# First token block of an FFN: normalised on GpSimd and transposed in fp32 ahead of its scale, in place of quantised rows transposed in bf16

**Profile.** One profiled execution on the slowest core, in us unless ns is written; L12 is line 12 of the kernel. 1 busy time (PEld: TensorE's weight loads), 2 busy tenths in 40 slices (PEclk: granted clock), 3 DMA queues, 4 the chain that ended last, 5 costly groups with the idle time before them and its releaser, 6 DMA issues.

```text
span 387.4 us, 5934 instructions
## 1 busy us (share of the span) xinstructions
PE 367.0 (95%) x2105; PEld 217.1 (56%) x2128; DVE 312.6 (81%) x592; ACT 263.0 (68%) x482; POOL 112.3 (29%) x174
## 2 busy tenths in 40 slices
PE   6989959999999897999999999999999999999995
PEld 4766838877886793454535545545444444444442
DVE  3479679999998868999999998978598686687653
ACT  1578756899886754889859896887999996600000
POOL 2645646878786690069000000000000000000000
PEclk9999969999999999999999999999999999999999
DMA  7999957977311561667739740000599999921123
GB/s 224 334 393 357 386 173 239 305 219 217 111 39 72 171 211 56 271 272 322 294 144 379 299 191 2 1 0 29 220 374 415 426 419 425 323 113 54 54 110 109
DMA packets 14529, 84.75 MB, mean 219 GB/s; under 512 B 1889, under 2 KB 2145, under 8 KB 5026
## 3 DMA queue, kind: packets, MB, share of 16 engines
q1 hardware_dynamic: 13840, 83.89, 57.6%
q10 hardware_dynamic: 658, 0.46, 0.5%
HBM read 54.99 MB, written 29.36 MB: 218 GB/s over the span
## 4 chain that ended last, share of the span: by engine, by line
PE 72%; DVE 16%; POOL 4%; issue 3%; DMA 2%; ACT 1%; DVEq 0%; POOLq 0%; SPq 0%; ACTq 0%
PE PS L1141 28%; PE PS L1110 16%; PE PS L1014 7%; DVE hmax L838 6%; PE PS L956 6%; PE PS L997 3%; DMA ring<-in_w1T 2%; DVE hmax L651 2%; PE PS L942 2%; PE PS L976 2%; PE PS L1008 2%; POOL ring L369 2%; DVE ring L797 2%; POOL w1q L371 2%; PE PS L964 2%
## 5 line engine op out<-in xcount | busy, mean ns | idle before, releaser
L536 ACT ACTIVATE ring<-PS,bias,sc 128x512 f32<-128x512 f32 x128 | 97.0, 782 | 23.8 <-PE PS L1110 9.8
L1110 PE MATMUL PS<-mid,w1q 128*128 128x512 bf16 x500 | 111.0, 379 | 2.1 <-DVE mid L825 1.1
L1141 PE MATMUL PS<-w2q,w1q 128*128 128x512 bf16 x501 | 110.0, 379 | 1.1 <-DVE w1q L908 0.6
L1141 PEld LDWEIGHTS PS<-w2q,w1q 128*128 128x128 bf16 x512 | 49.9, 98 | 60.9 <-issue 0.5
L1110 PEld LDWEIGHTS PS<-mid,w1q 128*128 128x128 bf16 x512 | 49.4, 98 | 60.7 <-ACT ring L536 1.4
L838 DVE TENSOR_REDUCE hmax<-ring 128x1 f32<-128x2048 f32 x30 | 67.5, 2278 | 5.4 <-ACT ring L536 5.4
L555 ACT ACTIVATE ring<-ring,sc 128x2048 f32<-128x2048 f32 x30 | 57.4, 1990 | 6.2 <-DMA ring<-spilled_hidden 6.2
L899 DVE TENSOR_SCALAR w1q<-ring 128x2048 bf16<-128x2048 f32 x30 | 36.6, 1224 | 22.8 <-PE PS L1141 19.3
L1014 PEld LDWEIGHTS PS<-w2q,ring 128*128 128x128 f32 x256 | 30.3, 198 | 6.9 <-issue 6.9
L1014 PE MATMUL PS<-w2q,ring 128*128 128x128 f32 x256 | 31.7, 284 | 0.0
L956 PE MATMUL PS<-ring 128*128 128x129 f32 x256 | 29.9, 275 | 0.0
(11 more groups left out here) (111 smaller groups left out, 408.2 us busy)
## 6 DMA issues: line engine op xcount, KB each, us to landing
spilled_hidden<-ring SPq DMA_DIRECT2D x20, 1024.0 KB, 3.9
ring<-spilled_hidden SPq DMA_DIRECT2D x20, 1024.0 KB, 8.2
ring<-in_ctx SPq DMA_DIRECT2D x8, 1024.0 KB, 9.7
ring<-in_ctxT SPq DMA_DIRECT2D x8, 1024.0 KB, 5.3
X<-in_x SPq DMA_DIRECT2D x7, 1024.0 KB, 12.6
out<-X SPq DMA_DIRECT2D x7, 1024.0 KB, 9.7
ring<-in_w1T SPq DMA_DIRECT2D x4, 1024.0 KB, 9.4
ring<-in_w2T SPq DMA_DIRECT2D x8, 512.0 KB, 3.4
```

What stands on the lines that cost most here:

```text
L536: nc.scalar.activation(ring[:, s * CH + c, (h % CH) * N:(h % CH + 1) * N], PS[:, hidden_bank(s, h), :], ACT.Gelu, scale=S1, bias=bias1[:, ...
L1110: mm = nc.tensor.matmul(PS[:, hidden_bank(s, h), :], w1v[:, k, h * P:(h + 1) * P], xqT[:, s, k, :], start=(k == 0), stop=(k == NH - 1))
L1141: mm = nc.tensor.matmul(PS[:, par * NT + i, :], hq[:, c, k, i * P:(i + 1) * P], w2v[:, kk, :], start=(kk == 0), stop=(kk == KH - 1))
```

**Starting point.**

| what | value |
|---|---|
| median of three runs | 389.68 us |
| the profiled execution | 389.17 us, its span 387.4 us |
| TensorE matmul busy | 367.0 us (95%) |
| VectorE busy | 312.6 us (81%) |
| ScalarE busy | 263.0 us (68%) |
| GpSimd busy | 112.3 us (29%) |
| first-layer matmuls L1110 | 111.0 us |
| GELU L536, 128x512 from PSUM | 782 ns each |
| VectorE L687, 128x512 f32, one operand in PSUM | 688 ns each |
| TensorE's granted clock, 146 to 154 us | 1.00 |

**Computes.**

```python
def reference(x, ctx, g_xattn, g_ffn, ...):          # x, ctx: (8, 512, 512) f32
    x = x + tanh(g_xattn) * channel_attention(layernorm(x), ctx, ctx, ...)
    x = x + tanh(g_ffn) * ffn(layernorm(x))
    return x

def ffn(x):                                           # 512 -> 2048 -> 512
    h = qlinear(x.reshape(-1, D), w1, b1)
    return qlinear(gelu(h), w2, b2)

def qlinear(x, w, b):                                 # one scale for the whole tensor
    sx = max(max|x|, 1e-6) / 127;  sw = max(max|w|, 1e-6) / 127
    return (round(x / sx) @ round(w / sw).T + b) * (sw * sx)
```

**Modification.** GpSimd normalises the four row tiles of batch 0 in step 6, in fp32 and without the scale, into the place of key rows that are no longer needed. TensorE transposes them in fp32 into PSUM banks 2 to 5 behind the last value product. Once `ISX` is there, VectorE (k = 0, 2) and ScalarE (k = 1, 3) multiply the turned rows by it and add `MAGIC`, VectorE subtracts `MAGIC` and writes `xqT` directly. The bf16 transposes and the evacuation of group 0 are gone, and folding `ISX` into `rstd` comes behind the rows of batch 0. Some of TensorE's filler products are placed anew. Renumbered semaphore counts are left out.

```diff
@@
+        y_first = flat[:, 0:NT * D].rearrange("p (i k d) -> p i k d", i=NT, k=NH)
@@ GpSimd
+                if b == B - 2:
+                    pool.wait_ge(g_done, B - 1)
+                    pool.wait_ge(ks_step, 3 * (B - 1))
+                    pool.wait_ge(nm_done, NT)
+                    pool.wait_ge(rstd_done, 1)
+                    for i in range(NT):
+                        nc.gpsimd.tensor_scalar(y_first[:, i].rearrange("p k d -> p (k d)"), X[:, 0, i, :],
+                                                nmean[:, i:i + 1], rstd[:, i:i + 1], ALU.add, ALU.mult).then_inc(yf_done, 1)
                 if 1 <= b < B - 1:
                     key_rows(b + 1)
@@ ScalarE
-            act.wait_ge(xs_step, 7)
-            for i in (1, 3):
-                nc.scalar.activation(ring[:, 3, i * D:(i + 1) * D], X[:, 0, i, :], ACT.Identity,
-                                     scale=rstd[:, i:i + 1], bias=nmr1[:, i:i + 1]).then_inc(ya_done, 1)
+            act.wait_ge(xT_done, 1)
+            act.wait_ge(xs_step, 5)
+            for k in (1, 3):
+                nc.scalar.activation(ring[:, 3, k * N:(k + 1) * N], PS[:, 2 + k, :], ACT.Copy, scale=ISX,
+                                     bias=MAGIC).then_inc(ya_done, 1)
@@ VectorE
             V.tensor_scalar(ISX, XROOT, QP, QP / MIN_RANGE, ALU.mult, ALU.min).then_inc(xs_step, 1)
             dve.wait_ge(xs_step, 5)
-            V.tensor_scalar(rstd[:, :], rstd[:, :], ISX, None, ALU.mult).then_inc(xs_step, 1)
-            dve.wait_ge(xs_step, 6)
-            V.tensor_tensor(nmr1[:, :], nmean[:, 0:NT], rstd[:, 0:NT], ALU.mult).then_inc(xs_step, 1)
+            def quantise_first():
+
+                yt = ring[:, 3, :].rearrange("p (k n) -> p k n", k=NH)
+
+                def shifted(k):
+                    V.tensor_scalar(yt[:, k], PS[:, 2 + k, :], ISX, MAGIC, ALU.mult, ALU.add).then_inc(y_done, 2)
+
+                def integers(k):
+                    if k % 2 == 0:
+                        dve.wait_ge(y_done, k + 2)
+                    else:
+                        dve.wait_ge(ya_done, (k + 1) // 2)
+                    V.tensor_scalar(xqT[:, 0, k], yt[:, k], MAGIC, None, ALU.subtract).then_inc(x0_done, 1)
+
+                dve.wait_ge(xT_done, 1)
+                dve.wait_ge(o_done, 4 * B)
+                shifted(0)
+                integers(0)
+                shifted(2)
+                for k in range(1, NH):
+                    integers(k)
@@
-                if first:
-                    normal(0, 2)
-                    normal(2, 2)
-                    for i in range(NT):
-                        to_integers(i)
@@
-            quantise_x(0, 0, 0)
+            quantise_first()
+            V.tensor_scalar(rstd[:, :], rstd[:, :], ISX, None, ALU.mult).then_inc(xs_step, 1)
             x_scale()
-            evacuate(0, 0)
             quantise_x(1, 1, 0)
@@ TensorE
             for i in range(NT):
-                pe.wait_ge(sq_done, NT * (B - 1) + i + 1)
-                keep_warm(3)
-            pe.wait_ge(rstd_done, B - 1)
-            keep_warm(4)
-            pe.wait_ge(mxd_done, B)
-            keep_warm(4)
+                pe.wait_ge(yf_done, i + 1)
+                for k in range(NH):
+                    mm = nc.tensor.transpose(PS[:, 2 + k, i * P:(i + 1) * P], y_first[:, i, k, :], ident[:, :])
+            mm.then_inc(xT_done, 1)
+            pe.wait_ge(x2_done, 4 * B)
+            keep_warm(3, 1)
+            pe.wait_ge(sq_done, 4 * B)
+            keep_warm(4, 1)
             pe.wait_ge(xs_step, 3)
-            across(3, XMAX).then_inc(x_all, 1)
-            keep_warm(3)
+            across(0, XMAX).then_inc(x_all, 1)
+            keep_warm(3, 1)
             pe.wait_ge(xs_step, 4)
-            keep_warm(4)
-            pe.wait_ge(xs_step, 6)
-            keep_warm(3)
-            transposes(0, 0)
+            keep_warm(4, 1)
+            pe.wait_ge(xs_step, 5)
+            keep_warm(2, 1)
@@ in the product of the first layer
-                        if h == 0 and k % 2 == 0:
-                            pe.wait_ge(xqT_done, 2 * g + 2 + k // 2)
+                        if h == 0 and g == 0:
+                            pe.wait_ge(x0_done, k + 1)
+                        elif h == 0 and k % 2 == 0:
+                            pe.wait_ge(xqT_done, 2 * g + k // 2)
```

More of the change, by code:

```diff
@@ L170, in gated_xattn_ffn @@
             ("q_done", "ks_step", "g_done", "sk_done", "rh_done"))
+        yf_done, x0_done = sem("yf_done"), sem("x0_done")
         kc_done, ya_done = sem("kc_done"), sem("ya_done")
@@ L764, in _ @@
             dve.wait_ge(x_all, 1)
-            V.tensor_reduce(XALL, spread(3), AX.X, ALU.max).then_inc(xs_step, 1)
+            V.tensor_reduce(XALL, spread(0), AX.X, ALU.max).then_inc(xs_step, 1)
             dve.wait_ge(xs_pow, 1)
@@ L769, in _ @@
             dve.wait_ge(xs_step, 5)
-            V.tensor_scalar(rstd[:, :], rstd[:, :], ISX, None, ALU.mult).then_inc(xs_step, 1)
-            dve.wait_ge(xs_step, 6)
-            V.tensor_tensor(nmr1[:, :], nmean[:, 0:NT], rstd[:, 0:NT], ALU.mult).then_inc(xs_step, 1)
             def x_scale():
                 V.reciprocal(SX, ISX).then_inc(xs_step, 1)
+                dve.wait_ge(xs_step, 7)
+                V.tensor_tensor(S1, SX, SW1, ALU.mult).then_inc(xs_step, 1)
                 dve.wait_ge(xs_step, 8)
-                V.tensor_tensor(S1, SX, SW1, ALU.mult).then_inc(xs_step, 1)
-                dve.wait_ge(xs_step, 9)
                 V.tensor_scalar(bias1[:, :], B1, S1, None, ALU.mult).then_inc(scales, 1)
+            def quantise_first():
[15 more added lines that the diff above has]
+                    integers(k)
             def quantise_x(g, s, turn):
@@ L785, in quantise_x @@
                     dve.wait_ge(xT_done, 2)
-                    dve.wait_ge(xq_done, 8)
+                    dve.wait_ge(xq_done, 4)
                 else:
@@ L793, in quantise_x @@
                 xq = ring[:, s * CH + 2, 0:CW // 2].bitcast(BF16)
-                first = isinstance(g, int) and g == 0
-                def normal(i, inc):
+                for i in range(NT):
                     V.tensor_scalar(yt[:, i, :], X[:, g, i, :],
                                     nmean[:, bass.ds(4 * g + i, 1)], rstd[:, bass.ds(4 * g + i, 1)],
[L799 to L807, removed]
-                if first:
-                    normal(0, 2)
-                    normal(2, 2)
-                    for i in range(NT):
-                        to_integers(i)
[L814 to L819, removed]
+                                    ALU.add, ALU.mult).then_inc(y_done, 1)
+                dve.wait_ge(y_done, 4 * g + 4)
+                V.tensor_scalar(xq, yt.rearrange("p i d -> p (i d)"), MAGIC, MAGIC, ALU.add,
+                                ALU.subtract).then_inc(xq_done, 4)
             def evacuate(g, s):
@@ L1064, in transposes @@
             def transposes(g, s):
-                pe.wait_ge(xqT_done, 2 * g + 1)
+                if g == 1:
+                    pe.wait_ge(x0_done, NH)
+                pe.wait_ge(xqT_done, 2 * g - 1)
                 if g == 2:
@@ L1069, in transposes @@
                 for i in range(NT):
-                    pe.wait_ge(xq_done, 4 * g + i + 1)
+                    pe.wait_ge(xq_done, 4 * (g - 1) + i + 1)
                     for k in range(NH):
@@ L1077, in _ @@
             w1v = w1q[:, :].rearrange("p (k n) -> p k n", k=NH)
+            pe.wait_ge(m_done, 4 * B)
+            pe.wait_ge(tn_done, 2 * B)
+            pe.wait_ge(s_done, 8 * B)
             for i in range(NT):
-                pe.wait_ge(sq_done, NT * (B - 1) + i + 1)
-                keep_warm(3)
-            pe.wait_ge(rstd_done, B - 1)
-            keep_warm(4)
-            pe.wait_ge(mxd_done, B)
-            keep_warm(4)
+                pe.wait_ge(yf_done, i + 1)
[6 more added lines that the diff above has]
+            keep_warm(4, 1)
             pe.wait_ge(xs_step, 3)
-            across(3, XMAX).then_inc(x_all, 1)
-            keep_warm(3)
+            across(0, XMAX).then_inc(x_all, 1)
+            keep_warm(3, 1)
             pe.wait_ge(xs_step, 4)
-            keep_warm(4)
-            pe.wait_ge(xs_step, 6)
-            keep_warm(3)
-            transposes(0, 0)
+            keep_warm(4, 1)
+            pe.wait_ge(xs_step, 5)
+            keep_warm(2, 1)
             pe.wait_ge(w1q_done, PIECES)
@@ L1097, in group @@
                     if g == 1 and h == 1:
-                        pe.wait_ge(xqT_done, 5)
+                        pe.wait_ge(xqT_done, 3)
                         pe.wait_ge(w2_step, 5)
```

**Outcome.** The edit hardly moved the run time (-0.36%).

The changed kernel took 388.55 us (median of 20 runs, 386.90 to 390.56) where the kernel before took 389.72 us (20 runs, 388.99 to 391.36). The ratio is 0.9964, with a 95% interval of 0.9949 to 0.9979: a gain of 1.17 us between the medians, a little over half of the 2.05 us that were forecast.

A forecast was written before the change was run, and what follows sets the result against it. The serial chain from the scale (ISX, 146.16 us) to group 0's first matmul (150.47 us) was taken to bind; TensorE starting as if at 148.4 gains 2.05 us, other work hidden, giving 387.6 us, range 386.3 to 389.1.

The forecast's parts named there:

- the path that was forecast: Attention to group 0: a serial chain binds, TensorE then runs almost without a gap, so its 2.05 us earlier start reaches the end.
- The chain behind the scale: Between ISX and group 0's first matmul: folding, bf16 transposes and evacuation leave, so TensorE starts as if 2.05 us earlier.
- GpSimd: Step 6: four added 128x512 operations, 0.69 us each, 2.75 us together, fit into the 3.04 us wait before L342.
- The fp32 transposes: Before group 0: sixteen, about 3.0 us, replace only TensorE fillers and should end before the scale is wanted.
- VectorE has room: First layer: VectorE gains only about 1 us, but its 1.75 us wait at 195.64 shows room while TensorE runs ahead.

**Why the prediction was right in direction and where it fell short.**

The forecast was 387.6 us, 2.05 us faster; the median came out 1.17 us faster, at 388.55 us. That lies inside the forecast range (386.3 to 389.1 us), but a change within 0.5%, which came true, had been given 0.40 and a larger gain 0.52. Nor does the hit bear out the path that was forecast: another engine than the one named set the gain. Step by step:

**The chain behind the scale: right, but its start before was read 0.2 us too late.** The forecast said that the bf16 transposes, the evacuation and the folding of the scale leave the chain from `ISX` (the input scale) to the first tile of group 0, for a start 2.05 us earlier. The trace shows 1.81 us at the transposes inside group 0 (9.44 us after `ISX` in place of 11.25). VectorE's two reads from PSUM took 0.75 us each where 0.66 us were reckoned, but most of the difference is a reading. The forecast took 150.47 us for the first matmul of group 0 in the kernel before, 4.47 us after `ISX`. Of the 32 matmuls ahead of those transposes that trace has only 31. The same TensorE list, traced with less work on VectorE behind the start of group 0, has all 32 and starts them 150.16 - 145.90 = 4.26 us after `ISX`:

```profile
150.47 6.94 PE L1110 MATMUL PS<-mid,w1q 128*128 128x512 bf16 x31 [1.09 <-DVE mid L825]
...
150.16 7.16 PE L1111 MATMUL PS<-mid,w1q 128*128 128x512 bf16 x32 [0.88 <-DVE mid L826]
```

**GpSimd: right, with nothing to spare.** The four operations of 128x512 took 3.03 us (2.75 were estimated) and had 3.04 us of idle time to fit in. The next operation on GpSimd came no later.

**The fp32 transposes: off the path.** The sixteen took 1.91 us (3.0 was the estimate), and TensorE went back to fillers behind them.

**"VectorE has room": wrong.** This is the step that failed, and with it the claim that whatever TensorE's start gains reaches the end. The prediction reckoned that VectorE's own list gains only about 1 us, which was right, and set this aside: it took a line of the chain of waits, 1.75 us of "issue" at 195.64 us in the kernel before, for idle time of VectorE. VectorE's own timeline of the kernel before shows that it was at work there; the last line is all that the view of its waits lists from 150 to 206 us:

```profile
195.19 4.47 DVE L838 TENSOR_REDUCE hmax<-ring 128x1 f32<-128x2048 f32 x2
199.58 1.91 DVE L797 TENSOR_SCALAR ring<-X,nmean,rstd 128x512 f32<-128x512 f32 x4
...
DVE hmax L838 <- ACT ring L536: 0.2, 1, 0.2
```

Two maxima run back to back from 195.19 us, and the next instruction follows at 199.58 us. From the scale to there VectorE has no wait at all (the 0.2 us stand at 205.24 us); the "issue" was a stretch that the chain, hopping from one instruction to the next, could put down to none of its steps. ScalarE, too, already waited 4.20 us near 200 us for VectorE's maxima of the hidden values. What reaches group 3 is therefore how much shorter VectorE's list became, 0.91 us (the start of normalising batch 1 moved from 4.62 to 3.71 us after `ISX`), and not TensorE's 1.81 us. **That is the main cause of the measured gain and of its size**, and runs on the chip show it. With a needless maximum of 1.21 us on VectorE the changed kernel fell back to the time of the kernel before (389.77 us), and its way from `ISX` to the transposes of batch 4, which stand inside group 3, grew by 1.14 us, to 60.00 us. With about 2.1 us less on VectorE, and seven more fillers to keep TensorE's clock up, that way shrank from 58.87 us (the fillers alone) to 57.13 us and the time to 386.66 us. The kernel before with the same relief of VectorE took 388.64 us, with a way of 58.93 us, so that without this limit (and with the fillers) the change is worth 1.8 us in the traces and 2.0 us in the medians.

**The clock of TensorE: not thought of.** The change has fewer fillers ahead of group 0. In two of the four traces with its TensorE list the granted clock fell from 1.00 to 0.50, that is from 2.4 to 1.2 GHz, between about 149 and 153 us; 31 matmuls then took 8.79 us in place of 7.10. Ahead of it TensorE had been at work in short pieces with pauses of 0.53 to 1.28 us, but so it had in the two traces in which the clock stayed, and what tells them apart is not shown. In both traces of the older list of fillers, and in both with seven fillers more, it stayed at 1.00 in this stretch. The Trainium skill, "TensorE: Matmul & The Clock Gate", section "What's actually happening", tells of two such states and lets recent activity decide between them. On the two states these traces agree, with 0.50 and 1.00.

The fall cost the measured kernel next to nothing, because VectorE's limit stood behind it in any case. The way from `ISX` to the transposes of batch 4 was 58.87 us with the fall and 58.86 us without it, and with seven fillers more and a clock of 1.00 around the start of group 0, the time was 389.12 us, against 389.06 us of the unaltered change in a run beside other runs of the kernel before. Once VectorE is relieved the fall does cost: the same way was 58.82 us in the trace with the fall and 57.13 us in the one with the fillers and without it.

How often the clock falls at this place in executions without a profile stays open, as their mean granted clock (0.977 to 0.995 for the changed kernel) does not tell where it was low. So does why the change's second set of runs came out at a ratio of 0.9987 where the first had 0.9964; the intervals overlap.

**What to carry to other kernels.**

When a start moves forward, ask of every engine that feeds the stages behind it whether its own list moved as far. Where an engine has no gap, its shift is all that is left at the place where the engines meet again: here 0.91 us of 1.81 us. Whether an engine has room is read from its own timeline (is there a gap?), not from the "issue" time of a chain of waits. And where an edit alters the filler products in front of a matmul stage, take more than one trace, since the clock may fall in one and not in the next, and a second limit can hide what it costs.

**What the runs showed of the hardware.**

- A single-source VectorE operation of 128x512 f32 took 0.75 us with its input in PSUM and about 0.54 us from SBUF (L797, before). Two such reads from PSUM stand in VectorE's new list, which is part of why it became only 0.91 us shorter. The Trainium skill, "VectorE: DVE Perf Modes", section "Why PSUM operands drop a tier", says that an fp32 operand in PSUM keeps such an operation at the single rate; the two durations go the same way.
- TensorE's granted clock can fall to 0.50 in one execution of a program and stay at 1.00 in another (149 to 153 us, 1.69 us of loss). Both traces with seven more fillers, which did not delay group 0 (its 31 matmuls start 2.51 us after `ISX` with them, 2.50 us without), had 1.00 there; that the fillers are the reason is suggested by so few traces and not shown.
- Sixteen fp32 transposes of 128x128 back to back took 1.91 us; a maximum over 128x1024 f32 took 1.21 us.
